# Graph network on eight cores: inputs in SBUF row order, the first pair's loads and scaling, and the attention weights on TensorE

## The chip, the cores and the metric

The kernel runs on the 8 NeuronCores of one Trainium2 chip. Each core works on its own 16 of the 128 graphs and never talks to another core. The time is device microseconds (us) of the slowest core. A core has TensorE (PE; its weight loads are listed as PEld), VectorE (DVE), ScalarE (ACT), GpSimd (POOL) and SyncE (SP), which here only issues DMAs; 16 DMA engines move the data.

## What is computed

For each graph (128 nodes, 256 features) four layers with a residual, in f32:

```python
def reference(x, adj, ...):
    h = relu(layernorm(x));  x = x + sage(h, adj)        # relu([h, adj@h / deg] @ W.T)
    h = relu(layernorm(x));  x = x + attend(h, adj)      # softmax over nodes of sum((q@k.T/8) * adj), times v
    h = relu(layernorm(x));  x = x + gcn3(h, adj)        # three times adj @ (h @ W) + b, relu between
    h = relu(layernorm(x));  x = x + diffuse(h, adj)
    return x

def diffuse(X, A, Wv, bv, aw, ab, Wk, bk):
    Xw = X @ Wv + bv
    sj, si = Xw @ aw[:256, 0], Xw @ aw[256:, 0]
    e = leaky_relu(sj[:, None, :] + si[:, :, None] + ab[0], 0.2)
    T = A * exp(e);  T = T / (T.sum(-1, keepdims=True) + 1e-12)
    H, Xk = 0, X
    for k in range(3):
        H = H + Xk @ Wk[k] + bk[k];  Xk = T @ Xk
    return relu(H)
```

`X @ Wv @ aw` is one product with the 256x2 matrix `Wv @ aw`, the attention weights, and a constant from `bv`, `aw` and `ab`. Both are made once in the kernel.

## The kernel before, in words

The 16 graphs of a core are 8 pairs, j = 0 to 7. Each stage of a pair is a step such as `turn0/3` (the transposes of layer 0 for pair 3). The text has one list of steps for each engine (TENSOR, SCALAR, VECTOR, GPSIMD), written out by hand; an engine works through its list strictly in that order, and semaphores join the lists. A step that waits so holds up all that stand behind it on its engine.

Products keep f32 accuracy by a split in two parts: ACT copies a value to a float32r `_hi` (for the weights L454, step `split`), DVE makes `_lo` as the rest (L600, `split`; L686, L694, L704 for other values), and a product is three float32r matmuls (L865, L866, L867). Transposes (L881), the products with the plain adjacency (L974 `near`, L986 `adj_k`) and the small transposes of a row or column (L993, L998) are plain f32.

A layer norm: DVE takes statistics (`stats`, L645) and the moments (`moments`, L653); POOL makes the inverse deviation by a power (`rstd`, L369 to L389, and for layer 0 a shift); ACT scales (L478), or DVE in layer 1 (`scale1`, L666). For pair 0 of layer 0 ACT scales one graph and DVE the other (`scale0/0`, L659).

Each PSUM bank is used in turn: step i of TENSOR takes bank i mod 8 and waits until the step eight places before it has been read.

SP issues all loads in one order: x of pair 0 in two halves, then adj for two pairs at once, x of pair 1, the first weight, and so on. Rows of x and of the weights are 1 KB, rows of adj and of its transpose 512 bytes. The weights land in buffers that later hold activations (`stage`). Biases are broadcast to all partitions from one row. At the end of the loads SP waits for all weights to be split and then loads `att_w` and a broadcast `att_vec`.

The attention weights are made by DVE in step `att_w/0`: four multiply-and-sum instructions (L626), two for the bias (L631) and a sum (L634), each waiting for the one before it. `split_att/0` splits the result on ACT (L458) and DVE (L605).

Before its first work PE does WARM_UP transposes of the identity (L1022).

The orders at the places that the change touches, of before:

```python
SCALAR: split/0 scale0/0 adj_hi/0 adj_hi/1 turn0/0 scale0/1 split/1 turn0/1 split/2 sage_y/0 scale0/2 ...
VECTOR: stats0/0 moments0/0 degree/0 degree_inv/0 degree/1 stats0/1 degree_inv/1 moments0/1 scale0/0 split/0 ...
        scale1/0 sage_y/3 moments0/5 moments0/6 split/3 scale1/1 turn1/0 split/4 stats1/2 ...
        prob_col/2 hid1/0 stats1/5 split/9 near1/1 turn1/4 moments1/5 ... quotient/3 att_w/0 stats1/6 ...
TENSOR: logit_row/2 qkv1/3 turn0/7 qkv0/3 prob_col/2 hid1/0 sage0/6 near1/1 turn1/4 adj_k/3 sage_y/7 near2/0 hid1/1
GPSIMD: rstd1/5 adj2_lo/0 rstd2/2 x1/6 rstd1/6 x1/7
```

Of the kernel before, what the change touches and what calls it, by code (L numbers as in the profile page):

```python
# [12 lines left out]
P = 128  # L22
BANKS = 8
WARM_UP = 28
# [21 lines left out]
    prob_col/3 sage0/7 adj_k/4 near2/1 turn1/5 supp3/0 turn1/6 hid1/2 logit_row/4 qkv0/5 qkv1/5 hid2/1 prob_col/4
    adj_k/5 near2/2 gcn1/0 logit_row/5 near1/3 gcn0/0 qkv1/6 qkv0/6 supp3/1 prob_col/5 hid2/2 turn1/7 adj_k/6 hid1/3
    logit_row/6 gcn1/1 qkv1/7 near1/4 gcn0/1 near2/3 supp3/2 prob_col/6 hid1/4 hid2/3 turn3/0 qkv0/7 gcn1/2 gcn0/2
    near1/5 adj_k/7 diff_y1/0 near2/4 diff_y0/0 hid1/5 logit_row/7 att_rows/0 supp3/3 turn3/1 near1/6 hid2/4 gcn1/3
    turn3/2 gcn0/3 prob_col/7 diff_y0/1 trans/0 near2/5 hid1/6 diff_y1/1 supp3/4 hid2/5 att_rows/1 diff_z/0 gcn0/4  # L50
# [8 lines left out]
    split/0 scale0/0 adj_hi/0 adj_hi/1 turn0/0 scale0/1 split/1 turn0/1 split/2 sage_y/0 scale0/2 turn0/2 sage_y/1
    scale0/3 sage0/0 sage1/0 adj_hi/2 sage_y/2 turn0/3 scale0/4 sage0/1 sage1/1 split/3 turn0/4 split/4 split/5  # L60
    adj_hi/3 sage_y/3 sage0/2 sage1/2 adj_hi/4 turn1/0 sage_y/4 sage1/3 split/6 turn1/1 sage0/3 scale0/5 adj_hi/5
    qkv0/0 qkv1/0 qkv1/1 turn0/5 qkv0/1 turn1/2 softmax/0 split/7 scale0/6 sage0/4 adj_hi/6 sage1/4 sage_y/5 turn0/6
    turn1/3 softmax/1 qkv0/2 qkv1/2 scale0/7 sage0/5 scale2/0 sage1/5 adj_hi/7 near1/0 softmax/2 sage_y/6 split/8
    qkv1/3 turn0/7 split/9 scale2/1 qkv0/3 near1/1 hid1/0 turn1/4 sage_y/7 adj2_hi/0 sage0/6 near2/0 qkv1/4
    softmax/3 sage1/6 hid1/1 qkv0/4 scale2/2 adj2_hi/1 hid2/0 split_att/0 near1/2 hid2_hi/0 adj2_hi/2 sage0/7
    sage1/7 turn1/5 supp3/0 near2/1 turn1/6 softmax/4 qkv1/5 qkv0/5 hid1/2 scale2/3 hid2/1 hid2_hi/1 near2/2 near1/3
    softmax/5 qkv1/6 qkv0/6 scale2/4 supp3/1 turn1/7 hid2/2 hid2_hi/2 adj2_hi/3 softmax/6 hid1/3 near1/4 adj2_hi/4
# [1009 lines left out]
```

## Time and profile before

| | |
|---|---|
| Median of 3 runs | 195.25 us (195.18 to 195.5) |
| Profiled execution | span 193.6 us on the slowest core (192.2 to 193.6) |
| PE busy | 178.1 us, 92% |
| DVE busy | 155.6 us, 80% |
| ACT busy | 123.8 us, 64% |
| POOL busy | 97.1 us, 50% |
| HBM read, written | 8.00 MB, 2.10 MB |

The span reaches from the first to the last instruction of a core in one profiled execution; the time of a run also has what lies around it. Busy shares are means over stages with different limits, and ends of matmuls are modelled, so a busy PE can still have short gaps.

### The profile page before, as it was taken

The numbers are of one execution on the slowest core, as the hardware profiler recorded it, in microseconds if no ns is written. First come the engines' busy times: TensorE is split into PE (matmuls) and PEld (weight loads), VectorE is DVE, ScalarE is ACT, GpSimd is POOL, SyncE is SP. The second block draws the span as 40 slices with busy tenths as digits, with TensorE's granted clock in tenths as the row PEclk, the third lists the DMA queues.
The fourth block names the chain that finished last, engine by engine and source line by source line (L and its number), as shares of the span: only waits on it lengthen the run. The fifth ranks groups of instructions, "written<-read, shape, count | busy, mean of one in ns | idle before, by whom it ended". The sixth has DMA issues, their size and how long they took to land.

```text
span 193.6 us, 4307 instructions; the slowest of 8 cores (192.2 to 193.6 us)
## 1 busy us (share of the span) xinstructions
PE 178.1 (92%) x1388; PEld 173.0 (89%) x1388; DVE 155.6 (80%) x502; ACT 123.8 (64%) x291; POOL 97.1 (50%) x174
## 2 busy tenths in 40 slices
PE   6429999998999999999899997999999999999892
PEld 6419999898998999889899996999999999999892
DVE  2286969999988899999989789888577778777734
ACT  2075788776875586367757797386773795676510
POOL 1375468867575353075509668004826213742372
PEclk9955999999999999999999999999999999999999
DMA  4899985200000400000000000000011000101113
GB/s 122 214 289 266 295 212 75 78 3 0 0 3 0 110 3 0 2 0 0 3 0 5 0 0 3 0 0 5 2 54 59 0 0 3 54 3 54 56 54 110
DMA packets 12918, 10.37 MB, mean 54 GB/s; under 512 B 992, under 2 KB 12768, under 8 KB 12896
## 3 DMA queue, kind: packets, MB, share of 16 engines
q1 hardware_dynamic: 12896, 10.10, 19.1%
q8 instruction: 11, 0.18, 0.4%
q14 instruction: 11, 0.09, 0.2%
HBM read 8.00 MB, written 2.10 MB: 52 GB/s over the span
## 4 chain that ended last, share of the span: by engine, by line
PE 55%; DVE 24%; issue 6%; POOL 5%; DMA 4%; ACT 4%; SPq 1%; DVEq 0%; ACTq 0%; POOLq 0%
PE bank L865 15%; PE bank L866 15%; PE bank L867 15%; DMA x<-in_x_dram 4%; PE bank L881 4%; PE bank L974 3%; DVE z_s L666 3%; DVE x L738 3%; DVE stats L645 2%; POOL rstd L375 2%; DVE near_lo_s L686 2%; DVE score_s L626 1%; ACT z_s L478 1%; DVE alpha_s L800 1%; DVE hT_lo_s L694 1%
## 5 line engine op out<-in xcount | busy, mean ns | idle before, releaser
L369 POOL TENSOR_SCALAR var_eps<-mean_var 128x2 f32<-128x2 f32 x32 | 8.5, 265 | 62.6 <-DVE mean_var L653 61.9
L865 PE MATMUL bank<-w_hop_lo,hT_hi_s 128*128 128x256 f32 (+1 forms) x96 | 28.2, 294 | 1.3 <-DVE hT_lo_s L694 1.3
L645 DVE BATCH_NORM_STATS2 stats<-x 128x6 f32<-128x256 f32 x64 | 23.7, 412 | 5.0 <-DMA x<-in_x_dram 4.8
L866 PE MATMUL bank<-w_hop_hi,hT_lo_s 128*128 128x256 f32 (+1 forms) x96 | 27.1, 282 | 0.0
L867 PE MATMUL bank<-w_hop_hi,hT_hi_s 128*128 128x256 f32 (+1 forms) x96 | 26.9, 281 | 0.0
L375 POOL TENSOR_TENSOR rstd<-var_eps,minus_half 128x2 f32<-128x2 f32 x32 | 23.8, 743 | 0.7
L881 PE MATMUL bank<-ident,z_s 128*128 128x128 f32 x96 | 15.5, 287 | 6.8 <-ACT z_s L478 6.0
L478 ACT ACTIVATE z_s<-x,shift,rstd 128x256 f32<-128x256 f32 x32 | 17.4, 594 | 6.1 <-POOL shift L389 6.1
L465 ACT ACTIVATE hT_hi_s<-bank 128x512 fp32r<-128x512 f32 x24 | 14.3, 596 | 8.1 <-PE bank L881 7.9
L865 PEld LDWEIGHTS bank<-w_hop_lo,hT_hi_s 128*128 128x128 f32 x96 | 18.1, 189 | 1.3 <-issue 1.3
L881 PEld LDWEIGHTS bank<-ident,z_s 128*128 128x128 f32 x96 | 11.6, 147 | 8.3 <-ACT z_s L478 6.6
L694 DVE SCALAR_TENSOR_TENSOR hT_lo_s<-bank,hT_hi_s 128x512 fp32r<-128x512 f32 x24 | 16.3, 680 | 3.1 <-ACT hT_hi_s L465 2.9
L867 PEld LDWEIGHTS bank<-w_hop_hi,hT_hi_s 128*128 128x128 f32 x96 | 18.1, 189 | 0.0
L866 PEld LDWEIGHTS bank<-w_hop_hi,hT_lo_s 128*128 128x128 f32 x96 | 18.1, 189 | 0.0
L426 POOL TENSOR_TENSOR x<-floored_s,x 128x512 f32<-128x512 f32 x7 | 9.1, 1295 | 15.3 <-DVE floored_s L815 11.6
L404 POOL TENSOR_TENSOR x<-sage_relu_s,x 128x512 f32<-128x512 f32 x8 | 10.4, 1302 | 4.7 <-ACT sage_relu_s L504 4.7
L465 ACT ACTIVATE near_hi_s<-bank 128x512 fp32r<-128x512 f32 x16 | 9.4, 595 | 5.0 <-PE bank L974 4.9
L686 DVE TENSOR_TENSOR near_lo_s<-bank,near_hi_s 128x512 fp32r<-128x512 f32 x16 | 10.8, 677 | 1.3 <-ACT near_hi_s L465 1.3
L865 PE MATMUL bank<-w_qkv_lo,hT_hi_s 128*128 128x384 f32 x32 | 11.6, 364 | 0.0
L738 DVE SCALAR_TENSOR_TENSOR x<-qkv_s,prob_col,x 128x256 f32<-128x256 f32 x16 | 10.9, 725 | 0.1
L866 PE MATMUL bank<-w_qkv_hi,hT_lo_s 128*128 128x384 f32 x32 | 10.8, 337 | 0.0
L867 PE MATMUL bank<-w_qkv_hi,hT_hi_s 128*128 128x384 f32 x32 | 10.8, 337 | 0.0
(153 smaller groups left out, 672.7 us busy)
## 6 DMA issues: line engine op xcount, KB each, us to landing
x<-in_x_dram SPq DMA_DIRECT2D x7, 256.0 KB, 6.9
out_dram<-x SPq DMA_DIRECT2D x7, 256.0 KB, 2.1
adj<-in_adj_dram SPq DMA_DIRECT2D x4, 256.0 KB, 6.8
adjT<-in_adj_t_dram SPq DMA_DIRECT2D x4, 256.0 KB, 7.2
qkv_s<-in_w_t_dram SPq DMA_DIRECT2D x2, 256.0 KB, 7.8
hid_s<-in_w_dram SPq DMA_DIRECT2D x2, 256.0 KB, 6.2
floored_s<-in_wk_dram SPq DMA_DIRECT2D x2, 256.0 KB, 9.8
x<-in_x_dram SPq DMA_DIRECT2D x2, 128.0 KB, 2.7
```

The source lines that it names most:

```text
L375: nc.gpsimd.tensor_tensor(rstd[l][j][:], var_eps[l][j][:], minus_half[:], ALU.pow).then_inc(got[f"rstd{l}"], 1)
L404: nc.gpsimd.tensor_tensor(xs[j][:], sage_relu[j][:], xs[j][:], ALU.add).then_inc(got["x1"], 1)
L465: nc.scalar.activation(halves[j][0][:], view(step, j, *dims), func).then_inc(hi[step], 1)
L478: last = nc.scalar.activation(z[l][j][:, g, :], xs[j][:, g, :], func, bias=shift[l][j][:, g:g + 1], scale=factor[:, g:g + 1])
L645: last = nc.vector.bn_stats(stats[l][j][:, g, :], xs[j][:, g, :])
L686: nc.vector.tensor_tensor(l[:], view(step, j, *dims), h[:].bitcast(F32), ALU.subtract).then_inc(read[step], 1)
L694: nc.vector.scalar_tensor_tensor(l[:].rearrange("p a b c -> p (a b c)"), view(step, j, 2 * fc * P), 0.0, h[:].bitcast(F32).rearrange("p a ...
L738: last = nc.vector.scalar_tensor_tensor(xs[j][:, g, :], qkv[j][:, g, 2 * att:], prob_col[j][:, g:g + 1], xs[j][:, g, :], ALU.mult, ALU.add)
L865: nc.tensor.matmul(out_ap, lh, rl, start=start, stop=False, skip_group_check=True)
L866: nc.tensor.matmul(out_ap, ll, rh, start=False, stop=False, skip_group_check=True)
L867: return nc.tensor.matmul(out_ap, lh, rh, start=False, stop=stop, skip_group_check=True)
L881: last = nc.tensor.transpose(v[:, g, c, :], z[l][j][:, g, c * P:(c + 1) * P], ident[:])
```

## The change

All inputs are laid out anew on the host. x, adj and its transpose of a pair stand in one array `given`, one 4-KB row for each partition, so a pair is one load of 512 KB; pair 0 is loaded in four parts (two halves of x and the transpose by SP, adj by ACT's own queue). The weights are stored by partition (rows of 2 KB; `w_qkv` as one load of 3-KB rows). Two of the biases come in one broadcast, the column-shaped constants in one load of 36-byte rows. No load waits for a step any more. The output has rows of 2 KB.

Pair 0's layer norm: DVE adds the epsilon (`first_variance`), POOL takes the power (`rstd_first`), DVE multiplies and scales both graphs. The two splits of `w_qkv` become one, so the later splits are numbered one lower. The attention weights are made by PE in the step `att_w/0`, from `Wv` transposed and the vector as columns; ACT and DVE split them from PSUM in `split_att/0`. WARM_UP goes from 28 to 36.

```diff
-WARM_UP = 28
+WARM_UP = 36
 TENSOR
-    ... qkv0/3 prob_col/2 hid1/0 sage0/6 near1/1 ...
+    ... qkv0/3 prob_col/2 att_w/0 hid1/0 sage0/6 near1/1 ...
 SCALAR
-    split/0 scale0/0 adj_hi/0 adj_hi/1 turn0/0 scale0/1 split/1 turn0/1 split/2 sage_y/0 ...
+    split/0 adj_hi/0 turn0/0 scale0/1 adj_hi/1 split/1 turn0/1 split/2 sage_y/0 ...
-    ... scale2/1 qkv0/3 near1/1 hid1/0 turn1/4 ... hid2/0 split_att/0 near1/2
+    ... scale2/1 qkv0/3 near1/1 split_att/0 hid1/0 turn1/4 ... hid2/0 near1/2
 VECTOR
-    stats0/0 moments0/0 degree/0 degree_inv/0 degree/1 stats0/1 degree_inv/1 moments0/1 scale0/0 split/0 ...
+    stats0/0 moments0/0 first_variance/0 degree/0 degree_inv/0 stats0/1 moments0/1 scale0/0 split/0 degree/1 degree_inv/1 ...
-    ... moments0/6 split/3 scale1/1 turn1/0 split/4 stats1/2 ...
+    ... moments0/6 scale1/1 turn1/0 split/3 stats1/2 ...
-    ... hid1/0 stats1/5 split/9 near1/1 ... quotient/3 att_w/0 stats1/6 ... moments2/5 split_att/0 moments3/0
+    ... hid1/0 split_att/0 stats1/5 split/8 near1/1 ... quotient/3 stats1/6 ... moments2/5 moments3/0
 GPSIMD
-    rstd0/0 rstd0/1 ...
+    rstd_first/0 rstd0/1 ...
...
+            first = given_pairs[0]
             for g in range(2):
-                sp.dma_start(xs[0][:, g, :], x_d[0][:, g, :]).then_inc(x_first_landed[g], DMA_INC)
-            load_adj(0)
-            load_x(1)
-            load_weight(0)
-            load_x(2)
-            load_adj_t(0)
-            load_weight(1)
-            load_x(3)
-            load_adj(1)
-            load_adj_t(1)
...
+                sp.dma_start(xs[0][:, g, :], first[:, g * feat:(g + 1) * feat]).then_inc(x_first_landed[g], DMA_INC)
+            load_weight(0, w_sage[0])
+            sp.dma_start(adj_t_sb[0], first[:, 2 * feat + 2 * P:]).then_inc(adj_t_first_landed, DMA_INC)
+            load_given(1)
+            load_weight(1, w_sage[1])
+            load_given(2)
+            load_weight(2, w_qkv_t)
+            load_given(3)
+            load_given(4)
+            load_given(5)
+            load_weight(3, w_later[0])
+            sp.dma_start(cols[:], columns).then_inc(small_landed, DMA_INC)
+            sp.dma_start(bias_rows[:].rearrange("p a o -> p (a o)"),
+                         rows[0:2 * feat].partition_broadcast(P)).then_inc(small_landed, DMA_INC)
+            load_given(6)
+            load_given(7)
+            load_weight(4, w_later[1])
+            load_weight(5, w_later[2])
+            sp.dma_start(flat(att_stage, whole), att_wt).then_inc(att_landed, DMA_INC)
...
         @block.scalar
         def _(act):
+            act.dma_start(adj_sb[0], given_pairs[0][:, 2 * feat:2 * feat + 2 * P]).then_inc(adj_first_landed, DMA_INC)
...
             def attention_hi(_):
-                act.wait_ge(att_made, 2 * fc)
-                nc.scalar.activation(w_att[0], att_cols_w[:], ACT.Copy).then_inc(w_hi, 1)
+                act.wait_ge(mm["att_w"], 1)
+                nc.scalar.activation(w_att[0], view("att_w", 0, fc, 2), ACT.Copy).then_inc(att_hi, 1)
...
             def attention_lo(_):
-                dve.wait_ge(w_hi, W_ATT)
-                nc.vector.tensor_tensor(w_att[1], att_cols_w[:], w_att[0].bitcast(F32),
-                                        ALU.subtract).then_inc(w_lo, 1)
+                dve.wait_ge(att_hi, 1)
+                nc.vector.tensor_tensor(w_att[1], view("att_w", 0, fc, 2), w_att[0].bitcast(F32), ALU.subtract)
+                nc.vector.tensor_tensor(att_bias[:], bank_of("att_w", 0)[:, 2 * fc:2 * fc + 1], att_c_col,
+                                        ALU.add).then_inc(read["att_w"], 1)
...
+            def first_variance(_):
+                dve.wait_ge(got["moments0"], 1)
+                nc.vector.tensor_scalar(var_eps[0][0][:], mean_var[0][0][:, :, 1], LAYERNORM_EPS, None,
+                                        ALU.add).then_inc(got["first_var_eps"], 1)
+
+            def scale_first(_):
+                dve.wait_ge(got["first_rstd"], 1)
+                dve.wait_ge(got["deg_floor"], 1)
+                nc.vector.tensor_tensor(rstd_deg[0][:], rstd[0][0][:], deg_floor[0][:],
+                                        ALU.mult).then_inc(got["first_rstd_deg"], 1)
+                dve.wait_ge(got["first_rstd_deg"], 1)
+                for g in range(2):
+                    last = nc.vector.tensor_scalar(z[0][0][:, g, :], xs[0][:, g, :], mean_var[0][0][:, g, 0:1],
+                                                   rstd_deg[0][:, g:g + 1], ALU.subtract, ALU.mult)
+                    last.then_inc(got["z0_first"], 1)
...
+            def attention_weights(_):
+
+                free_bank("att_w", 0)
+                pe.wait_ge(small_landed, DMA_INC * SMALL_LOADS)
+                pe.wait_ge(att_landed, DMA_INC)
+                v = view("att_w", 0, fc, 2)
+                for o in range(fc):
+                    for c in range(fc):
+                        nc.tensor.matmul(v[:, o, :], att_stage[:, c, o * P:(o + 1) * P], att_vec_cols[:, c, :],
+                                         start=c == 0, stop=c == fc - 1)
+                for c in range(fc):
+                    for s in range(2):
+                        last = nc.tensor.matmul(bank_of("att_w", 0)[:, 2 * fc:2 * fc + 1],
+                                                att_b_cols[:, c:c + 1].to_broadcast([P, P]),
+                                                att_vec_cols[:, c, s:s + 1], start=c == s == 0,
+                                                stop=c == fc - 1 and s == 1)
+                last.then_inc(mm["att_w"], 1)
```

## Rows read from the trace of the kernel before

**Rows 1.** The page: the chain that ended last, its shares of the span by engine.

```profile
PE 55%; DVE 24%; issue 6%; POOL 5%; DMA 4%; ACT 4%; SPq 1%; DVEq 0%; ACTq 0%; POOLq 0%
```

**Rows 2.** Spans of the cores, with their mean granted TensorE clock.

```profile
core 0: 193.6 us, clock 0.974
...
core 7: 192.2 us, clock 0.982
```

**Rows 3.** Core 0, timeline of PE: start, duration, engine, line, operation, count, idle before.

```profile
1.56 5.66 PE L1022 MATMUL bank<-ident 128*128 128x128 f32 x28 [1.56 <-POOL minus_half L361]
11.28 1.11 PE L881 MATMUL bank<-ident,z_s 128*128 128x128 f32 x4 [4.06 <-ACT z_s L478]
14.29 1.11 PE L881 MATMUL bank<-ident,z_s 128*128 128x128 f32 x4 [1.90 <-ACT z_s L478]
...
20.26 0.60 PE L881 MATMUL bank<-ident,z_s 128*128 128x128 f32 x4
...
24.25 0.60 PE L881 MATMUL bank<-ident,z_s 128*128 128x128 f32 x4
...
35.34 0.63 PE L881 MATMUL bank<-ident,z_s 128*128 128x128 f32 x4 [0.38 <-DVE z_s L666]
```

**Rows 4.** Core 7, timeline of PE.

```profile
22.80 0.60 PE L881 MATMUL bank<-ident,z_s 128*128 128x128 f32 x4
```

**Rows 5.** Core 0 by windows: length, busy PE PEld DVE ACT POOL, clock, DMA share, GB/s.

```profile
0.00:4.00 4.00, 2.44 (x12) 2.44 (x13) 0.43 (x1) 1.28 (x1) 0.74 (x7) 1.00 0.48 107
4.00:8.00 4.00, 3.22 (x18) 2.98 (x16) 1.43 (x7) 0.00 (x0) 1.17 (x4) 1.00 0.79 191
8.00:12.00 4.00, 0.72 (x4) 0.71 (x4) 2.84 (x12) 1.49 (x4) 1.56 (x5) 0.74 0.96 291
12.00:20.00 8.00, 6.10 (x29) 5.71 (x28) 5.54 (x19) 5.28 (x12) 5.30 (x15) 0.50 0.96 271
20.00:26.00 6.00, 6.00 (x53) 6.00 (x53) 5.44 (x20) 4.89 (x12) 3.48 (x8) 0.99 1.00 292
28.00:36.00 8.00, 7.62 (x65) 7.26 (x63) 6.82 (x18) 5.93 (x15) 7.25 (x11) 1.00 0.58 101
```

**Rows 6.** Core 0, timeline of DVE in the first 16 us.

```profile
9.45 0.75 DVE L645 BATCH_NORM_STATS2 stats<-x 128x6 f32<-128x256 f32 x2 [1.13 <-DMA x<-in_x_dram]
...
13.94 0.75 DVE L672 TENSOR_REDUCE deg<-adj 128x2 f32<-128x256 f32 x2 [0.18 <-DMA adj<-in_adj_dram]
```

**Rows 7.** The chain that ended last in 29 to 36 us: start, duration, work.

```profile
32.82 1.29 DVE w_qkv_lo L600
```

**Rows 8.** The same chain in 55 to 110 us.

```profile
70.38 0.41 DVE score_s L626
...
95.39 0.38 PE bank L865
```

**Rows 9.** Core 0, timeline of DVE and PE in 57.5 to 66.5 us.

```profile
60.96 0.73 DVE L645 BATCH_NORM_STATS2 stats<-x 128x6 f32<-128x256 f32 x2
...
61.05 1.13 PE L974 MATMUL bank<-adjT,z_s 128*128 128x128 f32 x8 [0.35 <-issue]
...
62.85 0.69 DVE L686 TENSOR_TENSOR near_lo_s<-bank,near_hi_s 128x512 fp32r<-128x512 f32 x1 [0.57 <-ACT near_hi_s L465]
...
63.86 0.69 DVE L694 SCALAR_TENSOR_TENSOR hT_lo_s<-bank,hT_hi_s 128x512 fp32r<-128x512 f32 x1 [0.32 <-ACT hT_hi_s L465]
```

**Rows 10.** Groups by line and form: busy us, mean ns of one, idle before.

```profile
L974 PEld LDWEIGHTS bank<-adjT,z_s 128*128 128x128 f32 x64 | 7.9, 191 | 0.9 <-issue 0.9
...
L458 ACT ACTIVATE w_hop_hi<-att_cols_w 128x4 fp32r<-128x4 f32 x1 | 0.2, 206 | 0.3 <-DVE att_cols_w L626 0.3
```

**Rows 11.** Core 0, timeline of POOL and DVE in 66 to 76 us.

```profile
69.39 0.22 POOL L369 TENSOR_SCALAR var_eps<-mean_var 128x2 f32<-128x2 f32 x1 [2.76 <-DVE mean_var L653]
...
70.81 1.29 POOL L404 TENSOR_TENSOR x<-sage_relu_s,x 128x512 f32<-128x512 f32 x1
...
74.36 0.74 DVE L645 BATCH_NORM_STATS2 stats<-x 128x6 f32<-128x256 f32 x2
```

More of the change, by code:

```diff
@@ L46 @@
[L46 to L50, printed above, removed]
@@ L56 @@
-    att_rows/7 diff_z/6 diffuse1/5 trans/7 diffuse1/6 diff_z/7 diffuse0/6 diffuse0/7 diffuse1/7
+    sage_y/3 sage1/2 sage_y/4 turn1/0 sage1/3 sage0/3 turn1/1 qkv1/0 qkv0/0 qkv1/1 turn0/5 adj_k/0 qkv0/1 logit_row/0
+    turn1/2 sage0/4 sage1/4 adj_k/1 prob_col/0 sage_y/5 logit_row/1 turn0/6 qkv1/2 turn1/3 qkv0/2 sage1/5 sage0/5
+    prob_col/1 adj_k/2 sage_y/6 near1/0 logit_row/2 qkv1/3 turn0/7 qkv0/3 prob_col/2 att_w/0 hid1/0 sage0/6 near1/1
+    turn1/4 adj_k/3 sage_y/7 near2/0 hid1/1 logit_row/3 qkv1/4 sage1/6 qkv0/4 hid2/0 sage1/7 near1/2 prob_col/3
@@ L57 @@
+    diffuse1/5 trans/7 diffuse1/6 diff_z/7 diffuse0/6 diffuse0/7 diffuse1/7
 """.split()
 SCALAR = """
[L59 to L67, printed above, removed]
@@ L85 @@
-    turn0/5 split/5 moments0/7 logit_row/0 stats1/3 quotient/0 turn1/2 degree/7 moments1/3 adj_k/1 prob_col/0
-    degree_inv/7 attend/0 logit_row/1 scale1/3 sage_y/5 stats1/4 stats2/0 quotient/1 moments2/0 turn1/3 turn0/6
-    moments1/4 prob_col/1 split/6 attend/1 adj_k/2 stats2/1 logit_row/2 moments2/1 split/7 near1/0 quotient/2
-    scale1/4 sage_y/6 split/8 turn0/7 prob_col/2 hid1/0 stats1/5 split/9 near1/1 turn1/4 moments1/5 adj_k/3 attend/2
-    scale1/5 stats2/2 logit_row/3 hid1/1 near2/0 moments2/2 sage_y/7 quotient/3 att_w/0 stats1/6 moments1/6 near1/2
@@ L90 @@
-    hid2/0 scale1/6 prob_col/3 attend/3 turn1/5 stats2/3 adj_k/4 supp3/0 turn1/6 near2/1 logit_row/4 hid1/2
-    moments2/3 quotient/4 bias/0 stats1/7 prob_col/4 adj_k/5 attend/4 stats2/4 logit_row/5 hid2/1 moments1/7 near1/3
-    moments2/4 quotient/5 gcn1/0 near2/2 scale1/7 prob_col/5 attend/5 gcn0/0 stats2/5 supp3/1 adj_k/6 turn1/7
-    stats3/0 logit_row/6 hid1/3 quotient/6 hid2/2 near1/4 moments2/5 split_att/0 moments3/0 gcn1/1 near2/3
-    prob_col/6 gcn0/1 stats3/1 attend/6 hid1/4 supp3/2 stats2/6 moments2/6 turn3/0 moments3/1 gcn0/2 gcn1/2 stats3/2
@@ L289, in build @@
[L289 to L292 removed]
+        w_halves = [w_agg, w_self, w_qkv, w_gcn[0], w_gcn[1], w_gcn[2], part(w_hop[2], 0, feat), w_hop[1], w_hop[0]]
+        w_stage = [t.rearrange("p (c o) -> p c o", c=fc) for t in stage]
+        W_NEEDED = {"sage_y": 1, "sage0": 2, "sage1": 2, "qkv0": 3, "qkv1": 3, "hid1": 4, "hid2": 5, "supp3": 6,
+                    "diff_y0": 7, "diff_y1": 7, "diff_z": 8, "diffuse0": 9, "diffuse1": 9}
@@ L471, in do @@
                 def do(j):
-                    act.wait_ge(got[f"shift{l}"], j + 1)
+                    act.wait_ge(got[f"shift{l}"], done(l, j))
                     wait_slot(act, f"z{l}", j, mm[user])
```

329 lines of the change are left out of this document (139 added, 190 removed).

## Prediction

> **What bounds the kernel now.** Read first the chain that ended last: more than half is TensorE (PE), a quarter VectorE (DVE) [rows 1]. Then ask where a microsecond gained is kept. The cores' spans differ by 1.4 us [rows 2], and the difference is made before the kernel is an eighth through: core 0 starts its fourth group of input transposes (turn0/3) at 24.25 us, core 7 at 22.80 [rows 3, 4], and what is left is the same, 193.6 - 24.25 = 169.35 and 192.2 - 22.80 = 169.40. So a shift of the start reaches the end one for one, and the slowest core's start sets the time.
>
> That start is a wait for loads. Warm-up transposes keep PE busy to 7.22 us, pair 0's transposes follow at 11.28, pair 1's at 14.29 [rows 3]. Ahead of pair 0's scaling in DVE's order stand pair 1's statistics, which wait for their load until 9.45 [rows 6]; from there to pair 1's transposes it is 14.29 - 9.45 = 4.84 us through DVE, POOL and ACT. PE's granted clock is 1.00 before this gap, 0.74 in 8 to 12 us, 0.50 in 12 to 20 (the 1.2 GHz level) and 0.99 after [rows 5].
>
> Later the chain lies on DVE: at 70.38 us it enters the attention weights' products and leaves DVE for PE only at 95.39 [rows 8]. Between is the block of L626 to L634, from 70.38 to 74.36, when the next statistics (stats1/6) begin [rows 8, 11]: 4.0 us that the change deletes.
>
> **The start (loads, four loads for pair 0, scaling on DVE).** The new order puts 1,311 kB at or before pair 1's load (x of pair 0, 262; its adj on ACT's queue, 131; w_agg, 262; adjT, 131; pair 1 whole, 524), where 786 kB stood before. So longer rows must pay for more bytes. By 4 us 4 x 107 = 428 kB had moved [rows 5]. The delay from bytes to a usable semaphore: the load of adj for pairs 2 and 3 closes 2,359 kB of queue, bytes that had moved at 12.0 us (428 + 4 x 191 + 4 x 291), and DVE got it at 13.94 [rows 5, 6]: 1.9 us. The rate: 271 GB/s while 512-byte and 1-KB rows are mixed (12 to 20 us), 292 with 1-KB rows alone (20 to 26), at a DMA share of 0.96 to 1.00, the engines full [rows 5]. If a byte costs a + b/row, with a mean row of 683 bytes in the mix (two of 512 to one of 1,024), rows of 2 to 4 KB give an estimated 320. Then pair 1 lands at 4 + 883/320 + 1.9 = 8.7 us and its transposes begin 4.84 later, at 13.5: 0.75 us earlier than core 0's 14.29. I take that. Bounds: with the old curve (191 GB/s to 8 us, then 291) the 1,311 kB have moved at 8.4, land at 10.3, transposes at 15.15, 0.85 later; at 350, no more than a fifth above the best stretch, 1.0 earlier.
>
> The Trainium skill ("DMA: Bandwidth & Descriptors", Specifications) states that 512 bytes are the least transfer for line rate. By it the rows of before were long enough and the rate stays where it was. The two stretches above lean the other way, by 8%. Taken at its word it gives the later landing above, and stands below as a rival.
>
> The rest of the start I cost at nothing. The longer warm-up (8 more at 5.66/28 = 0.20 us) ends at 8.8, under the wait for pair 1. ACT's issue of adj comes before its first work. DVE's scaling of one more graph now stands in pair 1's path (two graphs' statistics take 0.73 [rows 9], so one instruction over a graph some 0.4), while POOL is rid of pair 0's scale and shift; uncovered it would cost that 0.4.
>
> Does the clock stay up? PE's gap from 8.8 to about 10.4, one group, and a gap to 13.5 is shorter than the 7.22 to 14.29 of before, but has the same shape; I take the fall as unchanged.
>
> The bias rows, broadcast from one source, now stand ahead of pairs 6 and 7. The broadcasts of before moved at 101 GB/s (28 to 36 us) [rows 5]; 262 kB so cost 1.7 us more than at 292. Those pairs stand late in DVE's order of first statistics, and at 320 GB/s they come no later than before even so; at the old rate up to the 1.7 could reach PE, which belongs to the third rival.
>
> **The joint split of w_qkv.** The low half of w_v (1.29 us) stood on the chain at 32.82, before the scaling that PE awaited at 35.34 with 0.38 idle [rows 3, 7]. It joins an earlier split, under DVE's waits for ACT. PE cannot gain more than its idle time there: -0.4. Bounds: 0 to -1.3.
>
> **The attention weights.** Off DVE go 4.0 us. On come eight matmul calls (four for the columns, four for the bias; the words of the change say six) between prob_col/2 and hid1/0. A plain f32 call leaves two records (64 for 8 pairs of 4 calls [rows 10]) and eight records start within 0.89 us (1.13 less one record's tail) [rows 9], 0.11 each; with two moving columns the 128-column weight load remains, so 16 x 0.11 = 1.8 us. Bounds: 8 x 0.11 = 0.9 if one pass is enough; 16 x 0.191 = 3.05 if loads don't overlap [rows 10].
>
> Now the wait that this adds. ACT does split_att/0 after near1/1, in its order; DVE does it right after hid1/0 and waits for ACT. Behind it on DVE are stats1/5, the last weight split and near1/1's low half. In the trace DVE goes on at 60.96 with stats1/5, and reaches near1/1's half at 62.85, just freed by ACT [rows 9]. PE's near1/1 stood at 61.05 after 0.35 idle, so eight calls push it by 1.8 - 0.35 = 1.45: ACT is done at 64.3, split_att takes 0.2 on ACT [rows 10] and an estimated 0.3 on DVE, and stats1/5 starts at 64.8, 3.85 late. DVE's own idle times of 0.57 and 0.32 there [rows 9] take back 0.9: 2.95 late from then on. POOL's inverse deviation awaited DVE at 69.39 and its x1 sum ended at 70.81 + 1.29 = 72.1 [rows 11]; both come 2.95 later, the sum at 75.05. stats1/6 needs that sum. Before, DVE came to it at 74.36; now DVE stands there, its block gone, and waits until 75.05. The 4.0 us saved become +0.7. Bounds: at 0.9 us for the calls -0.2, at 3.05 +1.95; and if the wait is hidden, the 4.0 less the calls' 1.8, -2.2.
>
> Sum on the profiled execution: 193.6 - 0.75 - 0.4 + 0.7 = 193.15. The median of the runs, 195.25, lies 1.65 above the span, so 194.8: 0.25% less. The remaining edits (last stores in longer rows, waits of diff_z and diffuse on weights long split) have nothing waiting on them.
>
> **The rivals.**
> *The DVE block pays.* If split_att finds ACT done, the -2.2 counts: 193.6 - 0.75 - 0.4 - 2.2 + 1.65 = 191.9. For it: DVE is the unbroken chain there. Against: the written order of ACT. Chance 0.25.
> *The wait grows (slower).* Place: DVE at split_att. At 3.05 us for the calls the term is +1.95: 196.05. It ends above the time of before once the calls take over 2.3 us, where term three passes 1.15. Chance 0.17.
> *The loads don't get faster.* Start +0.85 in place of -0.75: 196.4. For it: the skill's rule and 525 kB more ahead of pair 1. Against: 191 GB/s at 4 to 8 us belongs to the 512-byte rows at the head of the queue. Chance 0.13.
> *The clock stays up* through the shorter gap. Pair 0's and 1's 24 matmuls at half clock take most of the stretch from 14.29 to 20.26 [rows 3]; at full clock about 1.5 us of it goes, the rest being ACT's: 193.3. Chance 0.07.
>
> **How the numbers follow.** The forecast's case has 0.38, its own range 194.0 to 195.6. One measurement of this kernel tells about 0.2% (0.4 us) from no change. Faster: 0.18 of the forecast, all of the first and last rival, 0.50. Same: 0.15 of the forecast, 0.03 of the second and third rival each, 0.20 with rounding. Slower: the rest, 0.30. The range goes from the first rival's 191.9 to the third's 196.4.
>
> **What would show it.** Pair 1's statistics start near 8.7 us and the second transposes near 13.5. No DVE split stands between sage_y/3 and scale1/1, and PE's gap at turn1/1 is gone. After hid1/0 DVE idles some 3 us for split_att, and again for x1 ahead of stats1/6. Sixteen records of the weights' matmuls take about 1.8 us. I am wrong if DVE is seen without these two waits, if pair 1 lands after 9.5, or if the clock row shows no half-speed stretch.

## The result: slower, and the profile after

The changed kernel takes 197.76 us (median of 4 runs, 197.53 to 198.17) against 195.26 (195.18 to 195.5): the ratio is 1.0136, 95% interval 1.0118 to 1.0154. The forecast was 194.8, a little faster, with 196.4 as its slowest case. Medians and ratios, here and below, leave out the few executions in which one die of the chip ran slow (205 to 213 us).

The page of the changed kernel, on its slowest core, core 2. The chain's shares by engine [rows 1]: DVE has lost 5 points, DMA has won as many.

```profile
PE 53%; DVE 19%; DMA 9%; issue 6%; POOL 4%; SPq 4%; ACT 3%; DVEq 0%; ACTq 0%; POOLq 0%
```

Spans and mean granted clock of the cores [rows 2]. They now differ by 3.5 us, where it was 1.4:

```profile
core 0: 192.3 us, clock 0.987
core 1: 194.8 us, clock 0.974
core 2: 195.8 us, clock 0.983
core 3: 194.7 us, clock 0.974
```

**The start.** Core 2 by windows (length, busy PE PEld DVE ACT POOL, clock, DMA share, GB/s) [rows 5]:

```profile
0.00:4.00 4.00, 2.44 (x12) 2.44 (x13) 0.60 (x2) 1.28 (x1) 0.73 (x7) 1.00 0.48 107
4.00:8.00 4.00, 3.43 (x26) 3.19 (x24) 1.33 (x7) 0.00 (x0) 0.70 (x1) 1.00 0.91 242
8.00:12.00 4.00, 0.46 (x3) 0.34 (x4) 1.97 (x8) 0.94 (x2) 0.84 (x3) 0.99 0.96 303
12.00:20.00 8.00, 5.79 (x30) 5.23 (x30) 6.42 (x23) 5.40 (x11) 4.07 (x13) 0.58 1.01 331
20.00:26.00 6.00, 5.73 (x50) 5.69 (x50) 4.13 (x16) 5.03 (x13) 4.38 (x10) 1.00 1.00 291
```

The loads do move faster, though less than these two cores say: on the mean of the eight cores 235 for 215 GB/s at 4 to 8 us, 315 for 267 at 12 to 20, and no more at 20 to 26 (284 for 285). PE's transposes of core 2 [rows 3] gain nothing by it:

```profile
11.54 0.97 PE L816 MATMUL bank<-ident,z_s 128*128 128x128 f32 x4 [4.11 <-DVE z_s L588]
14.73 1.12 PE L816 MATMUL bank<-ident,z_s 128*128 128x128 f32 x4 [2.21 <-ACT z_s L413]
20.31 0.66 PE L816 MATMUL bank<-ident,z_s 128*128 128x128 f32 x4 [0.27 <-ACT z_s L413]
24.37 0.60 PE L816 MATMUL bank<-ident,z_s 128*128 128x128 f32 x4
28.59 0.60 PE L816 MATMUL bank<-ident,z_s 128*128 128x128 f32 x4
33.39 0.60 PE L816 MATMUL bank<-ident,z_s 128*128 128x128 f32 x4
35.95 0.60 PE L816 MATMUL bank<-ident,z_s 128*128 128x128 f32 x4
```

Its DVE [rows 6] shows why. Pair 1's load lands at 9.96 (on the other cores at 8.67 to 9.4), and pair 6's holds DVE for 1.95 us:

```profile
9.96 0.75 DVE L564 BATCH_NORM_STATS2 stats<-given 128x6 f32<-128x256 f32 x2 [4.49 <-DMA given<-in_given_dram]
...
26.15 0.75 DVE L564 BATCH_NORM_STATS2 stats<-given 128x6 f32<-128x256 f32 x2 [1.95 <-DMA given<-in_given_dram]
```

And this is the kernel before on core 1, which I had not asked for. Pair 1's statistics run at 7.22 there, with no wait listed. Core 0's 9.45 [rows 6] is the latest of the eight: three cores stand at 9.23 to 9.45, five at 6.82 to 8.40, where the changed kernel has 8.67 to 9.96.

```profile
7.22 0.75 DVE L645 BATCH_NORM_STATS2 stats<-x 128x6 f32<-128x256 f32 x2
```

**The attention weights.** PE of core 0 and then of core 1, from logit_row/2 (L929) to logit_row/3, with the sixteen records of att_w/0 (L954, L958) between:

```profile
53.08 0.27 PE L929 MATMUL bank<-ident,logit 128*2 128x128 f32 x1
...
56.02 1.05 PE L954 MATMUL bank<-cols,floored_s 128*128 128x2 f32 x8
56.93 1.03 PE L958 MATMUL bank<-cols 128*128 128x1 f32 x8
...
65.91 0.27 PE L929 MATMUL bank<-ident,logit 128*2 128x128 f32 x1
```

```profile
53.98 0.27 PE L929 MATMUL bank<-ident,logit 128*2 128x128 f32 x1
...
68.34 0.27 PE L929 MATMUL bank<-ident,logit 128*2 128x128 f32 x1
```

The stretch from logit_row/2 to 3 takes 12.83 us on core 0 and 14.36 on core 1. In the kernel before it is 11.6 on every core; core 0 there:

```profile
55.02 0.27 PE L993 MATMUL bank<-ident,logit 128*2 128x128 f32 x1
66.63 0.27 PE L993 MATMUL bank<-ident,logit 128*2 128x128 f32 x1
```

Core 1's windows behind the small products name the difference. PE is busy all the time, but its granted clock falls to 0.50, the 1.2 GHz level, and 11 matmul records lie in 2 us in place of core 0's 20 (core 0 keeps 1.00):

```profile
58.00:60.00 2.00, 2.00 (x18) 2.00 (x19) 1.42 (x4) 1.15 (x3) 1.98 (x2) 0.94 0.00 0
60.00:62.00 2.00, 2.00 (x11) 2.00 (x11) 0.69 (x1) 0.33 (x1) 0.06 (x1) 0.50 0.00 0
62.00:64.00 2.00, 2.00 (x15) 2.00 (x14) 0.00 (x0) 0.08 (x1) 0.00 (x0) 0.71 0.00 0
64.00:66.00 2.00, 2.00 (x19) 2.00 (x18) 1.38 (x5) 1.60 (x4) 0.00 (x0) 1.00 0.00 0
```

DVE has both waits that were forecast, here on core 0: 1.96 us for ACT's half of split_att (3.09 on core 1), and 1.68 for POOL's x1 ahead of stats1/6:

```profile
62.17 0.16 DVE L540 TENSOR_TENSOR w_hop_lo<-bank,w_hop_hi 128x4 fp32r<-128x4 f32 x1 [1.96 <-ACT w_hop_hi L393]
...
72.42 0.75 DVE L564 BATCH_NORM_STATS2 stats<-given 128x6 f32<-128x256 f32 x2 [1.68 <-POOL given L334]
```

From logit_row/4 on nothing is lost: logit_row/4 to 7 takes 31.7 us against 31.9, logit_row/7 to the last matmul 77.0 on all cores of both kernels. Core 2 alone pays 1.18 more from its last matmul to the end: its last two stores take SP 1.95 us to issue, core 1's 1.11. SP on core 2, then on core 1:

```profile
191.72 1.95 SPq L276 DMA_DIRECT2D out_dram<-given x2
```

```profile
191.94 1.11 SPq L276 DMA_DIRECT2D out_dram<-given x2
```

This late last store is a cost beside the ones that I tested. In seven of the sixteen profiled executions the issue of the last store takes SP 1.0 to 1.7 us on one to four cores, 0.3 to 0.5 on all others. The old stores show it too (e4_att); the kernel before does not. It stands on the slowest core here and in e2_late, e6_order, e7_pair1_first and e8_start. No run was aimed at it, so its cause is open, and differences of a few tenths between the times of such kernels can come from it.

So core 2 against core 0 of before is: logit_row/2 +0.33, logit_row/2 to 4 +0.88, later -0.18, last store +1.18, in all 2.2. A core with the fall, core 1: start -1.04, logit_row/2 to 4 +2.39, later -0.13, in all 1.2. In the three other timed runs the slowest core (196.3, 195.9 and 195.6 us) has a mean clock of 0.972, 0.967 and 0.971; in the profiled one the four cores with the fall have 0.969 to 0.974, the four without 0.982 to 0.991. This points to the fall on those slowest cores but does not show it: single cores of the kernel before, which has no fall there, read 0.973 and 0.974.

### The profile page after: what moved, and what is told of

Its sections match the earlier page's. It is cut to its first block, busy times and chain, and to the rows that moved or that the text cites. A ratio compares the mean times of both kernels' runs of the same rounds, so it can differ in the third digit from the quotient of the medians.

```text
span 195.8 us, 4329 instructions; the slowest of 8 cores (192.3 to 195.8 us)
## 1 busy us (share of the span) xinstructions
PE 178.9 (91%) x1412; PEld 173.9 (89%) x1412; DVE 151.8 (78%) x492; ACT 122.7 (63%) x289; POOL 95.4 (49%) x170
## 4 chain that ended last, share of the span: by engine, by line
PE 53%; DVE 19%; DMA 9%; issue 6%; POOL 4%; SPq 4%; ACT 3%; DVEq 0%; ACTq 0%; POOLq 0%
PE bank L799 15%; PE bank L800 14%; PE bank L801 14%; DMA given<-in_given_dram 9%; PE bank L910 4%; DVE given L668 3%; PE bank L816 3%; DVE stats L564 2%; DVE near_lo_s L616 2%; SPq L239 2%; POOL rstd L300 1%; DVE z_s L596 1%; DVE alpha_s L730 1%; PE bank L969 1%; SPq L242 1%
## 5 line engine op out<-in xcount | busy, mean ns | idle before, releaser
L564 DVE BATCH_NORM_STATS2 stats<-given 128x6 f32<-128x256 f32 x64 | 23.8, 413 | 12.0 <-DMA given<-in_given_dram 9.8
L300 POOL TENSOR_TENSOR rstd<-var_eps,minus_half 128x2 f32<-128x2 f32 x31 | 23.1, 746 | 0.7
L413 ACT ACTIVATE z_s<-given,shift,rstd 128x256 f32<-128x256 f32 x32 | 17.4, 594 | 7.0 <-POOL shift L314 7.0
L400 ACT ACTIVATE hT_hi_s<-bank 128x512 fp32r<-128x512 f32 x24 | 14.3, 595 | 11.7 <-PE bank L816 11.6
L356 POOL TENSOR_TENSOR given<-floored_s,given 128x512 f32<-128x512 f32 x7 | 9.0, 1292 | 15.3 <-DVE floored_s L746 11.6
L334 POOL TENSOR_TENSOR given<-sage_relu_s,given 128x512 f32<-128x512 f32 x8 | 10.3, 1290 | 6.3 <-ACT sage_relu_s L439 6.3
L668 DVE SCALAR_TENSOR_TENSOR given<-qkv_s,prob_col,given 128x256 f32<-128x256 f32 x16 | 11.7, 772 | 0.1
L799 PE MATMUL bank<-w_qkv_lo,hT_hi_s 128*128 128x384 f32 x32 | 11.6, 364 | 0.0
## 6 DMA issues: line engine op xcount, KB each, us to landing
given<-in_given_dram SPq DMA_DIRECT2D x7, 512.0 KB, 11.6
```

What stands on the lines that cost most here:

```text
L300: nc.gpsimd.tensor_tensor(rstd[l][j][:], var_eps[l][j][:], minus_half[:], ALU.pow).then_inc(got[f"rstd{l}"], 1)
L334: nc.gpsimd.tensor_tensor(xs[j], sage_relu[j][:], xs[j], ALU.add).then_inc(got["x1"], 1)
L400: nc.scalar.activation(halves[j][0][:], view(step, j, *dims), func).then_inc(hi[step], 1)
L413: last = nc.scalar.activation(z[l][j][:, g, :], xs[j][:, g, :], func, bias=shift[l][j][:, g:g + 1], scale=factor[:, g:g + 1])
L564: last = nc.vector.bn_stats(stats[l][j][:, g, :], xs[j][:, g, :])
L668: last = nc.vector.scalar_tensor_tensor(xs[j][:, g, :], qkv[j][:, g, 2 * att:], prob_col[j][:, g:g + 1], xs[j][:, g, :], ALU.mult, ALU.add)
```

## The experiments

Four theories. **C**: PE's clock falls behind the small products. **D**: DVE's wait at split_att. **P**: PE's own 1.8 us. **L**: the loads. (In the expectations **A** is all of the weights together; the other letters are explained there.) The table is read from PE's timeline of all eight cores, one profiled execution of each kernel (means; turn0/1 is pair 1's transposes, l2 to l4 are logit_row/2 to 4); median and ratio to the kernel before (95% interval) are of timed runs.

| kernel | turn0/1 | l2, mean (latest) | l2 to l3 | l3 to l4 | us | ratio |
|---|---|---|---|---|---|---|
| before | 13.64 | 54.03 (55.02) | 11.62 | 14.25 | 195.26 | 1 |
| after | 14.01 | 53.97 (55.35) | 12.83 or 14.36 | 13.91 | 197.76 | 1.0136 (1.0118 to 1.0154) |
| e1_wide | 14.08 | 53.88 (55.07) | 12.83 | 13.89 | 196.71 | 1.0085 (1.0062 to 1.0108) |
| e2_late | 14.02 | 53.75 (54.67) | 12.82 or 14.38 | 13.10 | 197.2 | 1.0105 (1.0074 to 1.0136) |
| e4_att | 13.68 | 54.15 (54.88) | 12.86 or 14.40 | 13.91 | 198.31 | 1.0157 (1.0116 to 1.0198) |
| e3b_loads | 13.98 | 53.80 (54.28) | 11.65 | 14.25 | 195.13 | 1.0013 (0.9984 to 1.0041) |
| e5_both_cures | 14.04 | 54.04 (54.38) | 12.83 | 13.09 | 195.8 | 1.0033 (1.0013 to 1.0054) |
| e6_order | 13.34 | 53.36 (53.98) | 12.84 | 13.09 | 195.52 | 1.0015 (0.9995 to 1.0036) |
| e7_pair1_first | 12.70 | 53.36 (54.19) | 12.83 | 13.09 | 195.79 | 1.0021 (0.9999 to 1.0042) |
| e8_start | 12.76 | 53.21 (54.21) | 12.84 | 13.09 | 195.66 | 1.0034 (1.0009 to 1.0059) |
| e9_fill | 12.87 | 53.08 (54.53) | 12.85 | 13.09 | 194.93 | 0.9971 (0.9943 to 0.9999) |
| e11_dve_fill | 12.81 | 53.17 (55.36) | 11.65 | 14.24 | 193.85 | 0.9956 (0.9928 to 0.9984) |
| e10_trim | 12.86 | 52.76 (54.40) | 12.21 | 13.04 | 193.5 | 0.9891 (0.9861 to 0.9922) |
| e13_trim_again | 12.86 | 53.22 (54.41) | 12.21 | 13.04 | 193.47 | 0.9900 (0.9875 to 0.9926) |
| e12_degree | 12.93 | 52.35 (52.77) | 12.21 | 13.04 | 192.29 | 0.9852 (0.9832 to 0.9872) |
| e14_before_fill | 13.38 | 53.09 (53.69) | 11.61 | 14.26 | 194.7 | 0.9970 (0.9949 to 0.9992) |

### The attention weights: e1_wide, e2_late, e4_att, e3b_loads, e5_both_cures

```diff
# e1_wide
-    nc.tensor.matmul(v[:, o, :], att_stage[...], att_vec_cols[:, c, :], ...)
+    nc.tensor.matmul(v[:, o, :, :], att_stage[...], att_vec_cols[:, c, :].unsqueeze(1).to_broadcast([P, P // 2, 2]), ...)
-    ... att_vec_cols[:, c, s:s + 1], start=c == s == 0,
+    ... att_vec_cols[:, c, s:s + 1].to_broadcast([P, P]), start=c == s == 0,
# e2_late: VECTOR
-    hid1/0 split_att/0 stats1/5 split/8 near1/1 turn1/4
+    hid1/0 stats1/5 split/8 near1/1 split_att/0 turn1/4
```

> The changed kernel, but the sixteen small products of att_w/0 get a moving operand of 128 columns (the same two columns repeated 64 times) in place of two or one; the result is unchanged and the number of matmuls too. Theory C (PE's granted clock falls behind matmuls that move only one or two columns): no 0.5 stretch at 58 to 64 us on any core, logit_row/2 to logit_row/3 is 12.8 us on all eight cores in place of 12.8 on four and 14.4 on four; the cores that had the fall gain 1.5, the slowest core less (its late loads stay): 196.4 to 197.3 us. Theory D (DVE's wait at split_att is the whole loss, the clock has another reason): the fall stays on some cores, 197.8 within 0.3.

Theory C holds. On core 1 the two groups of eight still take the same place (56.81 and 57.81), and behind them the clock stays:

```profile
60.00:62.00 2.00, 2.00 (x20) 2.00 (x19) 0.69 (x1) 0.21 (x1) 0.00 (x0) 1.00 0.00 0
62.00:64.00 2.00, 2.00 (x20) 2.00 (x19) 1.02 (x5) 1.67 (x4) 0.00 (x0) 1.00 0.00 0
```

All eight cores take 12.83 us; the kernel gains 1.05. No core of the eight later executions with this width shows the fall.

> The changed kernel, with DVE doing split_att/0 behind near1/1 in place of right behind hid1/0, so that stats1/5, the last weight split and near1/1's low half no longer stand behind ACT. PE's list is untouched. Theory D (the wait is what costs): DVE's 2 to 3 us idle at split_att goes, logit_row/2 to logit_row/3 falls by 0.5 to 1.2 on every core, 196.6 to 197.3 us. Theory C: the clock still falls on about half the cores and these set the time, at most 0.3 gained. Theory P (PE's own 1.8 us is the cost): no change.

The wait is gone (core 0: the split starts with no idle time before it), and the clock still falls, on two cores:

```profile
63.43 0.15 DVE L540 TENSOR_TENSOR w_hop_lo<-bank,w_hop_hi 128x4 fp32r<-128x4 f32 x1
```

But the gain, 0.81 us on every core, comes between logit_row/3 and 4, a stage later than I had written: without the fall, l2 to l3 takes 12.82 us with the wait and without it. PE's own work sets that stretch (e10_trim shortens it), and the late DVE is felt behind it.

The two halves of the change, each alone (e4_att: the old loads and orders, `att_w/0` and `split_att/0` as in the changed kernel; e3b_loads: the reverse; a first form of it, e3_loads, asked for more SBUF than was left and has no time):

> The kernel before with the attention weights alone moved to PE, at the places of the changed kernel, with its own small loads at the end of the old queue; old loads, old scaling, two splits of w_qkv. Theory A (all of the loss): 197.2 to 198.0 us, with the clock fall at 60 us on some cores. Theory L: the loss is shared, and this one stands at 196.1 (without the clock fall) to 196.9. The forecast's own term alone: 195.9 to 196.0.

> The changed kernel with the attention weights made on DVE as before (its block of about 4 us at its old place, three more broadcasts of 128 KB at the end of the loads); so the new loads, pair 0's scaling and the joint split of w_qkv alone. logit_row/2 to logit_row/4 is 25.9 us on all cores as before, no clock fall at 60 us. Theory A (the attention weights are the whole loss, the start is as good as before and the joint split gives 0.55): 194.3 to 194.9 us. Theory L (the start loses what the joint split gives: logit_row/2 stands at 53.0 to 55.4 on the cores of the changed kernel, at 53.6 to 55.0 before): 195.0 to 195.8 us. As forecast for these two terms (0.75 and 0.4 gained): 194.1.

Theory A in what matters: e4_att is as slow as the whole change or slower, with the fall on five cores of its profiled run; e3b_loads is not told from the kernel before.

> The changed kernel with both edits of the attention weights: the moving operand of 128 columns, and DVE's split_att/0 behind near1/1. If the two costs are separate (1.5 us of clock on the cores that have it, 0.8 us of DVE's wait), logit_row/2 to logit_row/3 is 12.8 and logit_row/3 to logit_row/4 13.1 on all eight cores, 25.9 together as before, and the time is 195.5 to 196.2 us, what is left over the kernel before being the start. If they overlap, 25.9 is not reached and the time stays near 196.7.

The two costs are separate and add up: 12.83 + 13.09 = 25.92 us, the 25.87 of before. So, cured, the weights cost this stretch the same on PE as on DVE, and moving them is worth nothing. The time still lies 0.3% over the kernel before; over the timed runs the mean of all cores' spans is 192.66 us for 192.53 and that of the slowest core 193.71 for 193.34, and some 0.3 us more lie outside the spans. The 4.0 us taken off DVE bought back only the 1.8 us that PE took on.

### The start: e6_order, e7_pair1_first, e8_start

Both build on e5_both_cures; e8_start has both edits.

```diff
# e6_order: VECTOR
-    degree_inv/0 stats0/1 moments0/1 scale0/0 split/0 degree/1 degree_inv/1 stats0/2
+    degree_inv/0 scale0/0 stats0/1 moments0/1 degree/1 degree_inv/1 split/0 stats0/2
# e7_pair1_first: SP
+    sp.dma_start(given_sb[1][:, 0:2 * feat], given_pairs[1][:, 0:2 * feat]) ...
     load_weight(0, w_sage[0])
     sp.dma_start(adj_t_sb[0], ...)
-    load_given(1)
+    sp.dma_start(given_sb[1][:, 2 * feat:], given_pairs[1][:, 2 * feat:]) ...
...
+    load_given(6)
+    load_given(7)
     sp.dma_start(cols[:], columns) ...; sp.dma_start(bias_rows ...)
```

"The run before" in these texts is the kernel that the edit is made on: e5_both_cures for the first, e8_start for e9_fill, e9_fill for e10_trim.

> The kernel of the run before with another order of DVE's first steps: scale0/0 ahead of pair 1's statistics, split/0 behind degree_inv/1. Loads untouched. Theory O (the start is late because pair 0's scaling and the split stand in pair 1's path behind its load): pair 0's transposes start at 8.8 to 9 us in place of 10.3 to 11.6, pair 1's 0.6 to 1.0 after the same landing than now (4.8 becomes about 4), 0.6 to 1.0 us less in all. Theory B (pair 1's landing alone sets it): pair 0's transposes come earlier, pair 1's stay within 0.3 of 14.0, no gain.

Theory O by the rows: from the landing to pair 1's transposes it is 13.76 - 9.72 = 4.04 us on core 3, where it was 4.77, and pair 0's come at 7.13. PE's timeline:

```profile
7.13 0.60 PE L816 MATMUL bank<-ident,z_s 128*128 128x128 f32 x4
13.76 1.12 PE L816 MATMUL bank<-ident,z_s 128*128 128x128 f32 x4 [6.03 <-ACT z_s L413]
```

logit_row/2 comes 0.68 earlier on the mean, the latest core 0.40; the time (195.52 for 195.8) cannot tell it from nothing.

> The kernel with both cures, with another order of loads: pair 1's x (2-KB rows) right behind pair 0's x, 655 KB to its end in place of 1,311, then w_agg, adjT of pair 0 and the rest of pair 1; the bias rows' broadcast behind pairs 6 and 7. DVE's order untouched. Theory B (bytes ahead of pair 1): its statistics start at 6.5 to 7.5 us in place of 8.7 to 10.0, its transposes by 12.5 in place of 13.5 to 14.7, and DVE's wait for pair 6 at 23 to 25 us is gone: 1 to 1.5 us less, 194.3 to 195.0 us. Theory R (the start is slow for another reason: the first loads, or DVE, POOL and ACT behind them): transposes of pair 1 stay after 13.3, under 0.5 gained.

Theory B for the landing: 655 KB ahead land at 7.65 on core 1, and pair 6's wait is gone (turn0/4 to turn1/0 takes 4.34 us on all eight cores, up to 4.8 before the edit). The time does not follow. Cores 1 and 6 both start pair 1's transposes at 12.43, yet pair 2's at 19.83 and 18.35. Their windows, core 1 first:

```profile
16.00:18.00 2.00, 1.53 (x8) 1.24 (x7) 1.97 (x9) 1.32 (x4) 0.29 (x2) 0.50 0.97 341
```

```profile
16.00:18.00 2.00, 2.00 (x15) 1.73 (x14) 1.97 (x8) 1.51 (x4) 0.71 (x3) 0.95 0.93 238
```

One core has its full clock back there, the other not. Core 1 is also the slowest of this execution (194.1 us), and 1.5 of its 2.9 us over core 6 are the late last store.

> Both cures of the attention weights, DVE's order (scale0/0 ahead of pair 1's statistics) and pair 1's x ahead together, the bias rows behind pairs 6 and 7. If the two edits of the start add up, pair 1's transposes start at 11.3 to 12.2 us (12.7 on the mean with the loads alone, 13.3 with the order alone) and logit_row/2 stands at 52.5 to 53.0 on the mean. Theory K (the clock at the start now decides: PE stands at 1.2 GHz from about 12 us to a moment between 16.4 and 19.8 that differs from core to core): the slowest core keeps the late return, logit_row/2 up to 54 on one or two cores, 195.2 to 195.8 us, nothing gained. Theory E (an earlier start reaches the end on the slowest core too): 194.4 to 195.0.

The edits do not add up (12.76 for 12.70), the latest core stays at 54.21, the time at 195.66: theory K is left, and the next run tests it. The slowest core of this execution is not that one, though, but core 0 with a late last store.

### PE kept at work: e9_fill, e10_trim, e11_dve_fill, e12_degree, e13_trim_again, e14_before_fill

```diff
# e9_fill: PE, in turn0, behind its last transpose
+    for _ in range({0: 36, 1: 6}.get(j, 0)):
+        nc.tensor.transpose(bank[BANKS - 1][:, 0:P], ident[:], ident[:])
# e10_trim: for each c one product with both columns, not one for each s;  DVE adds the two sums
# e12_degree: SP and VECTOR
-    load_weight(2, w_qkv_t); load_given(3)
+    load_given(3); load_weight(2, w_qkv_t)
-    degree/2 degree/3 degree_inv/2 stats0/3 turn0/1 split/1 moments0/3
+    degree/2 degree_inv/2 turn0/1 split/1 degree/3 stats0/3 moments0/3
```

> The run before, with PE kept at work in the gaps of the start: 36 transposes of the identity behind pair 0's transposes and 6 behind pair 1's (nothing uses their result). Theory K (the half speed from 12 us on is the price of PE's idle gap): no 0.50 stretch between 12 and 20 us on any core, the first projections step by 0.12 us in place of 0.21, logit_row/2 at 51 to 52.5 on all cores, 193.0 to 194.0 us. Theory N (PE's clock falls there for another reason, or the loads set the pace anyway): the stretch stays, or logit_row/2 stays within 0.3 of the run before.

The clock follows theory K, except on the latest core. The mean clock of seven cores is 0.996 to 1.000 (0.980 to 0.988 in e8_start) and their logit_row/2 stands at 52.6 to 53.4; core 0 has 0.987 and 54.53. Its DVE, its PE and a window:

```profile
15.37 0.42 DVE L605 TENSOR_REDUCE deg<-given 128x2 f32<-128x256 f32 x1 [1.48 <-DMA given<-in_given_dram]
```

```profile
17.36 0.58 PE L802 MATMUL bank<-w_agg_lo,hT_hi_s 128*128 128x256 f32 x1 [2.00 <-DVE hT_lo_s L627]
```

```profile
16.00:20.00 4.00, 2.64 (x12) 2.65 (x13) 3.97 (x15) 1.33 (x3) 2.00 (x8) 0.66 0.96 266
```

DVE stands at degree/3 for pair 3's load, pair 1's low half is queued behind it, PE waits 2.00 us for that half, and then its clock stands at 0.50 as well (0.66 on the mean of this window).

The gain is less than theory K said. On the mean of the cores logit_row/2 comes 0.13 earlier (53.08 for 53.21), not at 51 to 52.5, and turn0/1 to turn0/2 takes 5.93 us for 6.09: at full clock too, something else sets that stretch on most cores, as theory N had it. Over the timed runs the mean span of the slowest core falls from 193.85 to 192.78 us; the median of 194.93 lies over the 193.0 to 194.0 that I had written.

> The run before, with the bias part of the attention weights as two products in place of four (both sums at once, added by one more DVE instruction): four records less on PE. Theory P (PE's own time for the weights lies on the path): logit_row/2 to logit_row/3 falls from 12.8 to about 12.4 on all cores, 0.4 us less in all. If DVE or ACT set that stretch: unchanged.

Theory P: 12.21 for 12.85, more than the 0.4 that I had written, and the time falls by 1.4: some 0.5 us more come far behind, after logit_row/7 (e13_trim_again). The bias part is four records now, here on core 1:

```profile
56.10 0.61 PE L968 MATMUL bank<-cols 128*128 128x128 f32 x4
```

> The same start (order, pair 1's x ahead, PE kept at work), but the attention weights made on DVE as in the kernel before. It tells whether moving them to PE is worth anything once nothing else is wrong: logit_row/2 to logit_row/4 took 25.9 us either way, so within 0.3 us of the run with the sixteen records on PE, and about 0.4 over the trimmed one.

With the weights on DVE logit_row/2 to 4 takes 25.89 us, on PE 25.94 and trimmed 25.25. The two medians of 193.85 and 194.93 differ by more than I had written, but their ratios overlap, and the mean of all cores' spans is 191.68 us with DVE and 191.65 with PE.

> The trimmed kernel, with pair 3's load ahead of w_qkv's and DVE's degree/3 and stats0/3 behind turn0/1's low half and split/1. In the runs with PE kept at work one or two cores still came late: DVE stood at degree/3 for pair 3's load (1.5 to 2.1 us) with pair 1's low half behind it, PE waited 2.0 to 2.4 us for that half, and after this gap its clock stood at 0.50. Theory G (that wait is what is left of the start's spread): no such wait before turn0/1's low half, logit_row/2 within 0.8 us over all eight cores, no core above 53.3, 192.3 to 193.2 us. Theory V (the spread comes from the loads themselves and moves to the next wait): one or two cores stay 1 to 2 us late at turn0/2 or turn0/4, 193.2 to 194.2.

Theory G: all eight cores have logit_row/2 between 51.90 and 52.77, turn0/1 to turn0/2 is down to 4.79 us on the mean (5.74 and 6.01 in the two runs of the trimmed kernel), and core 1 keeps its clock:

```profile
12.00:16.00 4.00, 3.99 (x35) 3.72 (x34) 3.90 (x12) 3.16 (x7) 1.50 (x5) 1.00 1.01 294
16.00:20.00 4.00, 3.42 (x28) 3.02 (x27) 3.04 (x13) 3.25 (x8) 2.19 (x6) 1.00 0.98 268
```

This is the version that beats both kernels: 192.29 us (191.99 to 192.66), 1.5% under the kernel before.

> The trimmed kernel once more, unchanged, as the one to compare with on the same chip. It took 0.55 us less from logit_row/7 to the last matmul than every other kernel (76.4 against 77.0 us), where nothing was edited. If this belongs to the kernel (eight instructions fewer ahead of it) it comes back; if it belonged to the place it ran at, 77.0 is back and logit_row/2 to logit_row/3 alone keeps 0.4 to 0.6 of the gain.

It came back: 76.47 us from logit_row/7 to the last matmul, and on all cores. It belongs to the kernel; why, is open. It is not the mere number of records: e11_dve_fill, with none of the sixteen, takes 76.98.

> The kernel before, untouched but for PE's start: 54 warm-up transposes in place of 28, 22 behind pair 0's transposes and 6 behind pair 1's. It tells what keeping PE at work is worth without the change. Theory K (the half speed at 12 to 20 us is the price of PE's idle gap): the stretch goes, turn0/1 to turn0/2 falls from 5.6 to about 4 us, 193.5 to 194.3 us. If the loads set the pace there: 195.0.

Theory K for the kernel before, in the rows: clock 1.00 from 12 to 20 us on core 0, turn0/1 to turn0/2 in 4.6 us for 5.6 (I had written 4). The gain, 0.3%, is less than I wrote, as turn0/2 to turn0/3 grows from 4.0 to 4.5 and 5.4 us on cores 5 to 7.

## Why the prediction was wrong, step by step

- **The attention weights, +0.7: the step that failed.** The runs, each against the kernel before as timed beside it, put this term at +1.8 us (the loss of the changed kernel less that of e5_both_cures) to +3.1 (e4_att). What it named was there: sixteen records in 1.8 us, DVE's wait of 2 to 3 us at split_att, the second wait for x1. On the cores without a clock fall the term measures +0.85 (logit_row/2 to 4 takes 26.72 for 25.87), 0.81 of it the wait (e2_late). What no step and no rival had is the clock: +1.53 us more on four of eight cores. I asked what the clock does only where PE is idle, at the start; here it fell while PE was shown busy; e1_wide, which ends the fall, takes 1.05 us off the kernel. The clock differs from one execution to the next: core 0's mean was 0.987, 0.972, 0.982 and 0.982 in four runs of the changed kernel. The Trainium skill ("TensorE: Matmul & The Clock Gate", Part 1) says of the slow matmuls at a kernel's start that their number changes from run to run for the same kernel. The runs here vary as well, but with a fall at 60 us. With eight cores, the slowest is likely to be one that fell; in the profiled execution it was core 2, which did not.
- **The start, -0.75: failed.** Loads and joint split together gave 0.0 us (e3b_loads) to +0.7 (e5_both_cures) where -1.15 stood. The forecast compared one landing, 9.45 on core 0, with an estimate of 8.7. Core 0 after has 8.67, just that, but it is the earliest of eight, and 9.45 was the latest of eight; on the mean pair 1 is read at 9.24 for 8.17. On core 2 it landed after 9.5 (9.96), which the forecast had named as a sign of being wrong. Pair 1's transposes come 0.37 later on the mean (14.01 for 13.64). The distance from landing to transposes was right (4.77 for 4.84), though 0.7 of it is pair 0's scaling and split, which I costed at nothing to 0.4 (e6_order). More bytes ahead cost what longer rows gave: 7.59 to 8.45 with 655 KB, 8.67 to 9.96 with 1,311.
- **The rate, 320 GB/s: met from 8 to 20 us, in part by luck.** The mean of the cores is 312 (8 to 12 us) and 315 (12 to 20), for 276 and 267 before. But the two readings behind the estimate were wrong. The stretch of 292 [rows 5] is not 1-KB rows alone: by the sizes of the packets in the trace, 30% of its bytes on core 0 are in 512-byte rows. The 191 at 4 to 8 us does not belong to 512-byte rows: they carry 13% there, and 48% at 8 to 12, which moved 291. And the forecast let 320 begin at 4 us, where the cores had 220 to 246 until 8. At 20 to 26 us rows of 2 and 4 KB, 84% of core 2's bytes, made no more than before (291 for 292). The Trainium skill ("DMA: Bandwidth & Descriptors", Specifications) has 512 bytes as the least transfer for line rate. The stretch at 20 to 26 agrees with it, the one at 8 to 20 does not.
- **The bias rows at nothing: failed.** Pair 6 was up to 1.95 us late; with the broadcast behind it (e7_pair1_first, with the new place of pair 1) turn0/4 to turn1/0 is no longer stretched on any core, where three cores of the changed kernel had 0.46 more. That degree/3 now waits for all of pair 3 stood in no step.
- **The joint split, -0.4: right.** turn1/0 to turn1/1 took 3.11 us and takes 2.57, a little more than the 0.38 of idle time that I had as its limit. The start ate it: e3b_loads, which has both, is not told from the kernel before.
- **The half-speed stretch at 12 to 20 us, unchanged: right.** It was a price that both kernels pay.
- **"The DVE block pays", 191.9: refuted.** With the wait and the clock cured (e5_both_cures) the block on DVE and the records on PE take the same 25.9 us. The chain that ended last lay on DVE there, but PE is full too, so 1.8 us on PE cost as much as 4.0 on DVE.
